# Box distances and angles on GpSimd during the scan and the cross attention

### Which function is being tuned?

```python
x_min, y_min, x_max, y_max = split(boxes)            # boxes: 4 x 256 x 4
cx, w = (x_min + x_max) * 0.5, x_max - x_min + 1.0   # cy, h likewise
delta_x = log(clip(abs((cx - cx.T) / w), 0.001))     # 4 x 256 x 256; delta_y likewise
delta_w = log(w / w.T)                               # delta_h likewise
mul = 100.0 * stack([delta_x, delta_y, delta_w, delta_h])
emb = concatenate([sin(mul), cos(mul)])              # 8 features of each pair of boxes
g = relu(emb @ Wg.T + bg)                            # weighs the scores of the box attention
```

### Which lines change?

The rows, the distances, the clip and the angles move from VectorE to GpSimd: the sums of the box rows in the scan, the rest in the cross attention. ScalarE's absolute values and logarithms move into the cross attention, ahead of chosen exponentials. The box inputs are loaded in the scan; VectorE's few small operations on each tile's own boxes run at the end of the scan. The sines, squares and cosines stay in the experts, at earlier steps. The buffer of turns is gone: the half-angle sines go straight into the feature buffer, and `powers` and `scan_h` of the scan lie in the buffer of the cross attention's exponentials.

```diff
-def box_centres_vector(dve, p): ...      # and box_apart_vector, box_clip_vector, box_angle_vector
+def box_own_vector(dve, p):
+    step = Link(dve, p.own_step)
+    dve.wait_ge(p.own_input, 16)
+    step(dve.tensor_tensor(p.cown[:, :, :], p.own[:, :, 0:2], p.own[:, :, 2:4], ALU.add))
+    dve.tensor_scalar(p.cown[:, :, :], p.cown[:, :, :], -0.5, None, ALU.mult).then_inc(p.own_centre, 1)
...
+def box_keys_pool(pool, p):
+    pool.wait_ge(p.inputs, 16)
+    pool.tensor_tensor(p.rows[:, 0:2, :], p.rows[:, 0:2, :], p.rows[:, 2:4, :], ALU.add).then_inc(p.key_sums, 1)
+
+def box_apart_pool(pool, p):
+    pool.wait_ge(p.key_sums, 1)
+    pool.wait_ge(p.own_centre, 1)
+    for b in range(B):
+        for t in range(KB * b, KB * b + KB):
+            for c in range(2):
+                ins = pool.tensor_scalar(p.d[:, t, c, :], p.rows[:, c, b * S:b * S + S], 0.5, p.cown[:, t, c:c + 1],
+                                         ALU.mult, ALU.add)
+        ins.then_inc(p.apart, 1)
+
+def box_clip_pool(pool, p):
+    for b in range(B):
+        pool.wait_ge(p.absolute, b + 1)
+        pool.tensor_scalar(box_tiles(p.d, b), box_tiles(p.d, b), 3e38, 1e-3, ALU.min, ALU.max).then_inc(p.clipped, 1)
+
+def box_angle_pool(pool, p):
+    for b in range(B):
+        angle = Link(pool, p.angle_step, 6 * b)
+        y = box_tiles(p.d, b)
+        n, part = (p.rows[:, i, :] for i in range(2))
+        pool.wait_ge(p.logged, b + 1)
+        pool.wait_ge(p.apart, B)
+        angle(pool.tensor_scalar(y, y, 100.0, 1.0, ALU.mult, ALU.mult))
+        angle(pool.tensor_scalar(n, y, float(1 / (2 * np.pi)), ROUND, ALU.mult, ALU.add))
+        for turn in (TWO_PI_HI, TWO_PI_LO):
+            angle(pool.tensor_scalar(part, n, -ROUND, -turn, ALU.add, ALU.mult))
+            angle(pool.tensor_tensor(y, y, part, ALU.add))
+        pool.tensor_scalar(y, y, BELOW_PI, -BELOW_PI, ALU.min, ALU.max).then_inc(p.angle_ready, 1)
...
 # scan_phase
             load_sync(sp, k, ins)
+            sp.wait_ge(k.weights_loaded, 16)
+            box_load_sync(sp, k, box, ins)
...
             narrow_prepare(pool, n, cross)
+            box_keys_pool(pool, box)
...
+            box_own_vector(dve, box)
+            box_sizes_vector(dve, box)
             dve.wait_ge(out_ready, 1)
...
-def narrow_scalar(act, k, n, s, kinds, scale, values):
+def narrow_scalar(act, k, n, s, kinds, scale, values, between=None):
     for item in s.plan:
         kind, b = item[:2]
+        if between:
+            between(item)
...
+ABSOLUTE_AT = (("X", 0, 2, 0), ("X", 0, 2, 1), ("X", 0, 3, 0), ("X", 0, 3, 1))
+LOG_AT = (("X", 1, 1, 0), ("X", 1, 2, 0))
 # cross_phase
+        @block.gpsimd
+        def _(pool):
+            box_apart_pool(pool, box)
+            box_clip_pool(pool, box)
+            box_angle_pool(pool, box)
...
+            def box_part(item):
+                if item in ABSOLUTE_AT:
+                    box_absolute_scalar(act, box, ABSOLUTE_AT.index(item))
+                elif item in LOG_AT:
+                    for b in PART_BATCHES[LOG_AT.index(item)]:
+                        box_log_scalar(act, box, b)
+                    if item == LOG_AT[0]:
+                        box_size_log_scalar(act, box)
+            narrow_scalar(act, k, n, s, 2, HD ** -0.5, None, box_part)
...
 # moe_phase
-ABSOLUTE_AT = (14, 17, 20, 23)
-LOG_AT = (28, 32)
-SINE_AT = (40, 44, 48, 52)
-SQUARE_AT = (42, 46, 50, 54)
+SINE_AT = (14, 18, 22, 26)
+SQUARE_AT = (16, 20, 24, 28)
...
-            box_sizes_own_vector(dve, box)
-            box_centres_vector(dve, box)
-            for b in range(B):
-                box_apart_vector(dve, box, b)
-            box_sizes_vector(dve, box)
+            box_size_angles_vector(dve, box)
             for e in range(E):
-                if e == 2:
-                    for b in range(B):
-                        box_clip_vector(dve, box, b)
-                elif e == 3:
-                    box_size_angles_vector(dve, box)
                 if e in (3, 4):
                     for b in PART_BATCHES[e - 3]:
-                        box_angle_vector(dve, box, b)
-                if e in (5, 6):
-                    for b in PART_BATCHES[e - 5]:
                         box_cosine_vector(dve, box, b)
```

More of the change, by code:

```diff
@@ L279, in box_prep_buffers @@
     p = Parts()
-    p.feat = sb("box_feat", [P, NT, NPAIR, S])
     p.rows = sb("box_rows", [P, 4, T])
     p.own = sb("box_own", [P, NT, 4])
-    p.ckey = sb("box_centre_key", [P, 2, T])
     p.cown = sb("box_centre_own", [P, NT, 2])
@@ L287, in box_prep_buffers @@
     p.d = sb("box_distance", [P, NT, 2, S])
-    p.turns = sb("box_turns_of", [P, NT, 2, S])
     p.ends = sb("box_ends", [P, 2, T // SIZE_CUT])
@@ L299, in box_prep_buffers @@
     p.size_inputs = k.sem("box_size_inputs")
-    p.centre_step = k.sem("box_centre_step")
+    p.own_centre = k.sem("box_own_centre")
+    p.key_sums = k.sem("box_key_sums")
     p.apart = k.sem("box_apart")
@@ L320, in box_tiles @@
     return a[:, KB * b:KB * b + KB, :, :].rearrange("p t c m -> p (t c m)")
-def box_sizes_own_vector(dve, p):
+def box_own_vector(dve, p):
     step = Link(dve, p.own_step)
     dve.wait_ge(p.own_input, 16)
+    step(dve.tensor_tensor(p.cown[:, :, :], p.own[:, :, 0:2], p.own[:, :, 2:4], ALU.add))
+    dve.tensor_scalar(p.cown[:, :, :], p.cown[:, :, :], -0.5, None, ALU.mult).then_inc(p.own_centre, 1)
     step(dve.tensor_tensor(p.size[:, :, :], p.own[:, :, 2:4], p.own[:, :, 0:2], ALU.subtract))
@@ L329, in box_sizes_own_vector @@
     dve.reciprocal(p.size[:, :, :], p.size[:, :, :]).then_inc(p.own_size, 1)
[L332 to L338, removed]
@@ L367, in box_cosine_vector @@
 def box_cosine_vector(dve, p, b):
     dve.wait_ge(p.half_sine, b + 1)
-    dve.tensor_scalar(p.feat[:, KB * b:KB * b + KB, 2:4, :], p.turns[:, KB * b:KB * b + KB, :, :], -2.0, 1.0,
-                      ALU.mult, ALU.add).then_inc(p.features, 1)
+    wave = p.feat[:, KB * b:KB * b + KB, 2:4, :]
+    dve.tensor_scalar(wave, wave, -2.0, 1.0, ALU.mult, ALU.add).then_inc(p.features, 1)
 SIZE_STEPS = 2
@@ L447, in box_sine_scalar @@
     act.wait_ge(p.angle_ready, b + 1)
-    act.activation(box_tiles(p.turns, b), box_tiles(p.d, b), ACT.Sin, scale=0.5).then_inc(p.half_sine_step, 1)
+    act.activation(p.feat[:, KB * b:KB * b + KB, 2:4, :], p.d[:, KB * b:KB * b + KB, :, :], ACT.Sin, scale=0.5)\
+       .then_inc(p.half_sine_step, 1)
     act.activation(p.feat[:, KB * b:KB * b + KB, 0:2, :], p.d[:, KB * b:KB * b + KB, :, :], ACT.Sin)\
@@ L454, in box_square_scalar @@
     act.wait_ge(p.half_sine_step, b + 1)
-    act.activation(box_tiles(p.turns, b), box_tiles(p.turns, b), ACT.Square).then_inc(p.half_sine, 1)
+    wave = p.feat[:, KB * b:KB * b + KB, 2:4, :]
+    act.activation(wave, wave, ACT.Square).then_inc(p.half_sine, 1)
 def box_load_sync(sp, k, p, ins):
@@ L492, with scan_phase @@
 HIGH_AT_LEVEL, MIDDLE_AT_LEVEL = (1, 3), (5, 6)
-def scan_phase(nc, k, ins, n, cross):
+def scan_phase(nc, k, ins, n, cross, box):
     s = norm_sems(k, "scan")
@@ L505, in scan_phase @@
     with ExitStack() as ctx:
-        powers = ctx.enter_context(nc.sbuf_tensor("powers", [P, LEVELS, 2, P], F32))
-        hs = ctx.enter_context(nc.sbuf_tensor("scan_h", [P, T], F32))
+        spare = n.e[:, :, :, :].rearrange("p r g s -> p (r g s)")
+        powers = spare[:, 0:LEVELS * 2 * P].rearrange("p (l a c) -> p l a c", a=2, c=P)
+        hs = spare[:, LEVELS * 2 * P:LEVELS * 2 * P + T]
         block = ctx.enter_context(nc.Block())
@@ L1148, in project_half, with cross_phase @@
     project_tiles(pe, k, bank + i, lhsT, w, i).then_inc(s.proj_ready, 1)
-def cross_phase(nc, k, n, s):
+ABSOLUTE_AT = (("X", 0, 2, 0), ("X", 0, 2, 1), ("X", 0, 3, 0), ("X", 0, 3, 1))
+LOG_AT = (("X", 1, 1, 0), ("X", 1, 2, 0))
+PART_BATCHES = ((0, 1), (2, 3))
+def cross_phase(nc, k, n, s, box):
     W = k.w
@@ L1185, in _ @@
             split_scalar_middle(act, n, s, "q", 0)
-            narrow_scalar(act, k, n, s, 2, HD ** -0.5, None)
+            def box_part(item):
[7 more added lines that the diff above has]
+            narrow_scalar(act, k, n, s, 2, HD ** -0.5, None, box_part)
             project_scalar(act, k, s)
@@ L1201, in _ @@
             project_tensor(pe, k, s, n.att, W["wo0"])
-ABSOLUTE_AT = (14, 17, 20, 23)
-LOG_AT = (28, 32)
-SINE_AT = (40, 44, 48, 52)
-SQUARE_AT = (42, 46, 50, 54)
-PART_BATCHES = ((0, 1), (2, 3))
+SINE_AT = (14, 18, 22, 26)
+SQUARE_AT = (16, 20, 24, 28)
 FIRST_EXPERTS = 2
@@ L1220, in hidden_part, with moe_phase @@
     return (e, r % FC, r // FC) if e == 0 else (e, r // 2, r % 2)
-def moe_phase(nc, k, ins):
+def moe_phase(nc, k, ins, box):
     s = norm_sems(k, "moe")
@@ L1248, in moe_phase @@
         c1, c2, c3, c4 = (sb(f"moe_c{i}", [P, NT]) for i in range(4))
-        box = box_prep_buffers(nc, k, ctx)
+        box.feat = sb("box_feat", [P, NT, NPAIR, S])
         block = ctx.enter_context(nc.Block())
@@ L1258, in _ @@
                       .then_inc(w2_loaded[i], 16)
```

(12 more changed lines are left out.)

### Where does the old version spend its time?

How to read it: one execution, slowest core, us unless ns; L and a number is a source line. 1 busy time by engine, 2 the same in 40 slices (tenths; PEclk the granted TensorE clock), 3 DMA queues, 4 the chain that set the end, 5 groups by cost and what they waited for, 6 DMA issues and landing times. The chain is left out here.

```text
span 662.1 us, 11810 instructions
## 1 busy us (share of the span) xinstructions
PE 559.1 (84%) x4791; PEld 376.8 (57%) x4796; DVE 388.9 (59%) x863; ACT 276.3 (42%) x390; POOL 16.6 (3%) x20
## 2 busy tenths in 40 slices
PE   5965768895999999973679977799999999999885
PEld 3752434443577766752434536386678568667563
DVE  4466778865363694177778744836635643663444
ACT  2442645672566799215457652051133015013112
POOL 5000000000000000040000000000000000000000
PEclk9988878997999999977869997989999999999798
DMA  5000000002900004300000008202500620340001
GB/s 200 1 0 0 2 1 1 2 1 62 325 1 1 1 0 170 128 2 0 1 1 2 1 2 230 54 1 31 65 2 1 67 29 2 40 55 1 2 1 32
DMA packets 24552, 25.17 MB, mean 38 GB/s; under 512 B 2548, under 2 KB 20884, under 8 KB 24212
## 3 DMA queue, kind: packets, MB, share of 16 engines
q1 hardware_dynamic: 24212, 23.43, 15.0%
q10 hardware_dynamic: 288, 1.00, 0.4%
HBM read 19.00 MB, written 5.41 MB: 37 GB/s over the span
## 5 line engine op out<-in xcount | busy, mean ns | idle before, releaser
L1390 PEld LDWEIGHTS ps<-w,hidden 128*128 128x128 f32 x512 | 65.9, 192 | 28.8 <-issue 24.4
L1390 PE MATMUL ps<-w,hidden 128*128 128x128 f32 x512 | 66.4, 275 | 1.4 <-ACT hidden L1352 1.4
L1848 DVE SCALAR_TENSOR_TENSOR box_e<-ps,box_e 128x512 f32<-128x512 f32 x64 | 41.0, 685 | 44.0 <-PE ps L1724 43.7
L1379 PE MATMUL ps<-zT,w 128*128 128x512 f32 x128 | 64.8, 595 | 1.3 <-DMA w<-in_w 1.3
L1795 ACT ACTIVATE box_e<-ps 128x1024 f32<-128x1024 f32 x32 | 32.7, 1023 | 65.8 <-PE ps L1708 65.3
L1782 ACT ACTIVATE box_factors<-ps 128x512 f32<-128x512 f32 x16 | 9.6, 597 | 98.2 <-PE ps L1743 98.2
L1352 ACT ACTIVATE hidden<-ps 128x512 f32<-128x512 f32 x64 | 36.4, 597 | 32.0 <-PE ps L1379 31.9
L974 ACT ACTIVATE cross_e<-ps 128x1024 f32<-128x1024 f32 x32 | 32.7, 1024 | 30.2 <-PE ps L904 30.0
L974 ACT ACTIVATE rotary_e<-ps 128x1024 f32<-128x1024 f32 x32 | 32.8, 1024 | 26.8 <-PE ps L904 26.2
L1833 DVE TENSOR_REDUCE box_top<-ps 128x4 f32<-128x1024 f32 x32 | 38.4, 1215 | 9.1 <-PE ps L1692 8.7
L1320 DVE SCALAR_TENSOR_TENSOR x<-ps,comb,x 128x128 f32<-128x128 f32 x64 | 17.8, 344 | 43.8 <-PE ps L1390 43.7
(11 more groups left out here) (259 smaller groups left out, 957.3 us busy)
## 6 DMA issues: line engine op xcount, KB each, us to landing
pair_features<-box_feat SPq DMA_DIRECT2D x4, 1024.0 KB, 5.7
box_pairs<-pair_features SPq DMA_DIRECT2D x64, 64.0 KB
w<-in_w SPq DMA_DIRECT2D x8, 256.0 KB, 5.9
box_rows<-in_box_rows SPq DMA_DIRECT2D x1, 2048.0 KB, 8.8
wide<-in_wide SPq DMA_DIRECT2D x4, 512.0 KB, 5.6
w<-in_w SPq DMA_DIRECT2D x1, 1536.0 KB, 9.2
box_pairs<-size_waves SPq DMA_DIRECT2D x16, 80.0 KB
weights<-in_weights ACTq DMA_DIRECT2D x1, 844.0 KB, 7.4
```

Of the source, the lines that this page charges most:

```text
L1379: pe.matmul(k.ps[:, 4 + i % 4, :], w1[:, e, tile(c)], k.zT[:, half(part)], start=True, stop=True).then_inc(hidden_ready, 1)
L1390: mm = pe.matmul(k.ps[:, 2 * (e % 2) + t // 4, tile(t % 4)], h[:, e % 2, c, tile(t)], w2[:, e, c, :], start=(c == 0), stop=(c == FC - 1))
L1848: ins_ = dve.scalar_tensor_tensor(out=part, in0=k.ps[:, G_BANK + 2 * (n % 2) + r, :] .rearrange("p (h q) -> p h q", h=H), scalar=1e-6, in1 ...
```

### What were the times without the change?

| | before |
|---|---|
| time, median of 3 runs | 664.67 us |
| the profiled execution's own time | 663.85 us |
| its span in the trace | 662.1 us |
| PE busy | 559.1 us (84%) |
| DVE busy | 388.9 us (59%) |
| ACT busy | 276.3 us (42%) |
| POOL busy | 16.6 us (3%), 20 instructions |
| mean granted TensorE clock | 0.931 |

### What happened to the run time?

Change in run time: +3.3%.

The changed kernel takes 687.83 us (median of 4 runs, 686.6 to 689.02) beside 665.59 us of the kernel before on the same chip (4 runs): a ratio of 1.0326, 95% interval 1.0293 to 1.0359. It is slower by some 22 us. The profiled execution has a span of 686.6 us, against 662.1 us before, so 24.5 us are to be found in the trace.

A forecast was written before the change was run, and what follows sets the result against it. TensorE bounds the experts; in the cross attention no engine is full and ScalarE's delays count where its idle time is short. Terms +3.5 +3.5 +0.5 -0.5 = +7 us gave 671.5 us, range 663.5 to 683.

The forecast's parts named there:

- GpSimd counted only by its end: Cross attention: GpSimd idle, its angles from near 103 us probably just fit before the stage's end near 157 us.
- GpSimd's rate: Cross attention: from a memset of 2.56 us for 2944 elements, 28 angle operations need at least 25 us, perhaps about 50.
- ScalarE's part: Cross attention: absolute values and logarithms ahead of exponentials delay the path where ScalarE's idle time is short, 3.5 us each.
- 3.5 us for the absolute values: Cross attention: 1.71 us a batch, four times ahead of consecutive exponentials; of 6.8 us about 3.5 on the path.
- 3.5 for the logarithms with their table loads: Cross attention: each pair 2.00 us, 4.6 with a table load either side; about 4.5 left after idle time, say 3.5.
- 0.5 for the scan: End of the scan: VectorE's five box operations add perhaps 0.5 us.
- the way to the other side: Three rotating banks absorb ScalarE's extra work, exponentials and logarithms need no table loads, experts' gaps close: about 663.5 us.
- 0.5 us was expected back: Experts: removing shadowed VectorE and ScalarE work gives back at most 1.37 us of TensorE's idle time; 0.5 us counted.

### Why was the prediction wrong?

The forecast was slower, at 671.5 us with 663.5 to 683 as the range; the changed kernel takes 687.83 us. The way was right, the size was not.

- **The step that failed: GpSimd counted only by its end.** It was taken as idle, so that its 25 to 50 us of angles would cost nothing if they ended before the cross attention did. They did: 39.9 us of work, over at 148 us, some 30 us before the stage. But while a GpSimd instruction ran, many of VectorE's small operations between SBUF tiles lasted until it ended, 2.40 us instead of 0.23 us in the worst case, and some of these stand in chains that TensorE waits for. That is the main cause of the measured outcome: 13.5 of the 24.5 us in the span are lost while only GpSimd does box work. With the angles taken off GpSimd and the rest of the change kept, apart from the sines' and cosines' places, the kernel takes 670.34 us, 17 us less; with GpSimd's 28 operations alone added to the kernel before, on data that no one reads, it takes 686.64 us, 20 us more than before, some 2 us of them by the memset that fills the data. The Trainium skill says this in "SBUF — State Buffer", section "Who interferes with whom": the two engines share one pair of SBUF ports, which the first to start holds for its whole instruction; a VectorE operation with two SBUF inputs contends for it with a GpSimd instruction that reads SBUF, a copy, cast or scalar operation can contend in a two-port mode, and a `tensor_reduce` never does. The trace agrees: the subtraction between two SBUF tiles goes from 226 to 949 ns, a cast from 227 to 781 ns, and the reductions take 1221 ns in both kernels.
- **TensorE's clock enlarged the loss.** In the 34.4 us in which GpSimd's angles cost most, 21.4 us before, TensorE's idle time grew by 7.9 us and its busy time for the same products by 5.1 us, with a granted clock of 0.77 instead of 1.00; with the angles off GpSimd the clock is 0.92 there. The waits come first, and the forecast had no term for either. How much would be lost at the full clock was not tried.
- **GpSimd's rate was estimated well.** A memset's rate gave at least 25 us for the angles, and about 50 us at twice that; they took 39.9 us, with 1.05 us per 1024 elements for one operand and 2.35 us for two. The Trainium skill's "GPSIMD Engine Reference", section "Performance versus the Vector engine", states 4497 ns for an addition of 2048 elements; here one took 4513 ns.
- **ScalarE's part and the scan came near in their sum, less so in their terms.** 3.5 us for the absolute values, 3.5 for the logarithms with their table loads and 0.5 for the scan made 7.5 us. With the angles off GpSimd the cross attention's last exponential starts 6.67 us late. But 1.56 us of that are there at the first exponential, the absolute values add 2.08 us and the logarithms 3.07 us, so the nearness of the sum is in part luck. The box operations at the end of the scan, seven and not five, cost next to nothing: the addition behind them starts 1.27 us after the products that it reads, 1.20 us before the change. The stage starts 0.91 us later than before, but 1.25 us later in the run with GpSimd's work alone, whose scan is unchanged, so single traces do not size this term. The four table loads, the point on which the way to the other side rested, did come.
- **The experts gained nothing, where 0.5 us was expected back.** From the first hidden tile to the rotary's start they take 2.9 us more than before (20.93 us late grows to 23.82). The sines at earlier steps make TensorE wait 2.9 us for the Gelu instead of 1.4; with the old steps, and the angles back on VectorE, it is 1.4 again. The first eight hidden products, which the other part comes from, took 5.96 us instead of 3.67, with a granted clock of 0.50 in the stretch around the stage's start against 0.64 before. They are as slow (5.82 us) with the angles back on VectorE; why the clock is lower there was not tried.

In the span, the 24.5 us are then about 6.6 us up to the end of ScalarE's box work, 13.5 us in the rest of the cross attention, and 4.4 us behind it, most of them in the experts; within the first part a few tenths also come from GpSimd's distances at the stage's start, beside which VectorE's first normalizing operations take 0.77 us instead of 0.60 and an addition 1.10 us instead of 0.69.

### What carries over to other kernels?

An engine with an empty row in the profile is not free: before work is moved to GpSimd beside a busy VectorE, look at which of VectorE's operations run between SBUF tiles there and whether a chain of them is waited for. Cutting each GpSimd instruction in four shortened the single waits, and the third of four batches ended 8.3 us less late; but GpSimd's busy time for the angles grew from 39.9 to 53.8 us and reached into the last batch, and the kernel took 685.57 us instead of 687.83. Putting the angles where VectorE had idle time and TensorE set the pace removed their cost: the kernel took 670.34 us. And work that already runs in the shadow of a full TensorE has little to give back: at most 1.37 us here, and nothing came.

### What did the runs show of the hardware?

- VectorE's held operations lasted to the end of the GpSimd instruction beside them, also beside a memset, which only writes: two normalizing operations from SBUF took 2.76 us beside a memset of 2.66 us, 0.60 us without.
- GpSimd itself was hardly held in this kernel: its 28 angle operations lasted 1.04 to 1.08 us and 2.34 to 2.36 us throughout. One of the 16 distance operations, which ran into a VectorE addition of 128x512 elements, took 0.90 us instead of 0.47.
- Not every operation between SBUF tiles waits: the reciprocals took 253 ns in both kernels, and an operation that started just before a GpSimd instruction took its usual 0.18 us.
- GpSimd's instructions of 256 elements cost 406 and 727 ns, where a quarter of the long ones would be 262 and 588 ns.
